# A pooled-values product as one stacked product of rounded halves, in an attention and mixture-of-experts block

**Profile.** How to read it: one execution, slowest core, us unless ns; L and a number is a source line. 1 busy time by engine, 2 the same in 40 slices (tenths; PEclk the granted TensorE clock), 3 DMA queues, 4 the chain that set the end, 5 groups by cost and what they waited for, 6 DMA issues and landing times.

```text
span 775.1 us, 14121 instructions
## 1 busy us (share of the span) xinstructions
PE 699.5 (90%) x3990; PEld 564.3 (73%) x3990; DVE 617.8 (80%) x1824; ACT 373.9 (48%) x1249; POOL 248.0 (32%) x327
## 2 busy tenths in 40 slices
PE   3989659799999999999999999999999999998976
PEld 0448547587878788787878787877777778887765
DVE  4559583578989898989898989898889898988774
ACT  1653326445555555555554545454545454545321
POOL 1547402122323232323242414142423233333222
PEclk9655758989999999999999999999999999999998
DMA  7523101100010101000101010100010001000000
GB/s 227 173 55 118 51 0 28 41 1 16 9 29 7 29 7 29 7 29 7 29 7 29 7 29 7 29 7 29 7 29 7 29 7 29 7 26 11 15 7 28
DMA packets 23317, 23.86 MB, mean 31 GB/s; under 512 B 2736, under 2 KB 20928, under 8 KB 23232
## 3 DMA queue, kind: packets, MB, share of 16 engines
q1 hardware_dynamic: 23296, 23.60, 10.5%
HBM read 18.79 MB, written 4.80 MB: 30 GB/s over the span
## 4 chain that ended last, share of the span: by engine, by line
PE 65%; DVE 15%; issue 8%; ACT 7%; POOL 2%; DMA 1%; DVEq 1%; SPq 0%; POOLq 0%; ACTq 0%
PE ps L521 18%; PE ps L522 17%; PE ps L523 17%; DVE pT_l L1523 2%; PE ps L704 2%; PE ps L554 2%; ACT probs L1064 2%; PE ps L555 2%; DMA both<-in_L_wmod_dram 1%; DVE nmax L1513 1%; ACT hf L1026 1%; PE ps L688 1%; PE ps L726 1%; POOL rs L463 1%; PE ps L782 1%
## 5 line engine op out<-in xcount | busy, mean ns | idle before, releaser
L521 PE MATMUL ps<-wgu_h,fh 128*128 128x512 f32 x320 | 135.6, 424 | 0.3 <-DVE shared L1601 0.3
L522 PE MATMUL ps<-wgu_l,fh 128*128 128x512 f32 x320 | 127.7, 399 | 0.0
L523 PE MATMUL ps<-wgu_h,fl 128*128 128x512 f32 x320 | 127.3, 398 | 0.0
L1064 ACT ACTIVATE probs<-ps,nmax 128x130 f32<-128x130 f32 x256 | 90.8, 369 | 52.5 <-DVE nmax L1513 52.5
L1101 ACT ACTIVATE both<-ps 128x256 f32<-128x256 f32 x160 | 59.2, 379 | 70.0 <-PE ps L523 70.0
L1610 DVE SCALAR_TENSOR_TENSOR prod<-both,w,ps 128x128 f32<-128x128 f32 x256 | 77.6, 345 | 9.9
L474 POOL TENSOR_TENSOR both<-both,prod 128x256 f32<-128x256 f32 x64 | 47.0, 734 | 107.5 <-DVE prod L1610 107.5
L1597 DVE SCALAR_TENSOR_TENSOR both<-both,ps 128x256 f32<-128x256 f32 x160 | 66.2, 414 | 8.5 <-ACT both L1101 5.2
L523 PEld LDWEIGHTS ps<-wgu_h,fl 128*128 128x128 f32 x320 | 61.1, 191 | 14.8
L521 PEld LDWEIGHTS ps<-wgu_h,fh 128*128 128x128 f32 x320 | 61.2, 191 | 9.7 <-DVE prod L1610 0.6
L522 PEld LDWEIGHTS ps<-wgu_l,fh 128*128 128x128 f32 x320 | 61.2, 191 | 8.2
(11 more groups left out here) (291 smaller groups left out, 1990.8 us busy)
## 6 DMA issues: line engine op xcount, KB each, us to landing
x<-in_L_attn_x_dram SPq DMA_DIRECT2D x4, 1024.0 KB, 7.6
out_dram<-x SPq DMA_DIRECT2D x32, 128.0 KB, 1.7
gate_a<-gates SPq DMA_DIRECT2D x16, 128.0 KB, 3.0
gate_f<-gates SPq DMA_DIRECT2D x16, 128.0 KB, 3.2
both<-in_L_wmod_dram SPq DMA_DIRECT2D x3, 512.0 KB, 7.4
both<-in_L_attn_Wo_dram SPq DMA_DIRECT2D x4, 256.0 KB, 3.8
both<-in_L_ffn_w_gate_dram SPq DMA_DIRECT2D x2, 512.0 KB, 3.9
both<-in_L_ffn_w_up_dram SPq DMA_DIRECT2D x2, 512.0 KB, 3.7
```

What stands on the lines that cost most here:

```text
L521: pe.matmul(out_, lh, rh, start=start, stop=False, **kw)
L522: pe.matmul(out_, lh, rl, start=False, stop=False, **kw)
L523: return pe.matmul(out_, ll, rh, start=False, stop=stop, **kw)
L1064: ins = act.activation(probs[:, h, :], ps[:, A0 + g % 3, NK * s:NK * s + NK], ACT.Exp, bias=nmax[:, h:h + 1], accum_out=psums[:, h:h + 1])
```

**Timings so far.**

- time, median of 3 runs (lowest to highest): 774.74 us (766.83 to 777.53)
- the profiled execution's own time: 776.89 us
- its span: 775.1 us
- TensorE busy: 699.5 us (90%)
- VectorE busy: 617.8 us (80%)
- ScalarE busy: 373.9 us (48%)
- GpSimd busy: 248.0 us (32%)
- mean granted TensorE clock: 0.933
- chain that ended last, by engine: PE 65%, DVE 15%, issue 8%, ACT 7%, POOL 2%

**Computes.**

```python
remote = Tq - LW                      # 256 - 128
pool = lambda a: jnp.concatenate([a[:, :, :remote].reshape(Bq, HKV, nblk, MB, a.shape[-1]).mean(axis=3),
                                  a[:, :, remote:]], axis=2)
k_sem2, k_geo2, v2 = (pool(k_sem), pool(k_geo), pool(v))
...
probs = jax.nn.softmax(scores, axis=-1)
out = jnp.einsum('bhqk,bhkd->bhqd', probs, v2)
return out @ Wo
...
x = x + ga * attn(h)
h = _layernorm(x, axis=-1) * (1 + cb) + sb
x = x + gb * ffn(h)
```

**Change tried.** The pooled probabilities are written three times side by side (96 columns), so that one transpose gives 96 rows. ScalarE copies these rounded into `ppT`, and VectorE replaces the last 32 rows with what the rounding left over. The pooled values are loaded three times into 96 rows of `upd`, ScalarE copies them rounded into `vw_r`, and GpSimd replaces the first 32 rows with what the rounding left over. One 96-row product of rounded operands takes the place of the 32-row product in fp32. The gated attention update is written back to its PSUM bank, and `kpool` and `vw_in` share the room of other tiles.

```diff
-        vwb = sb("vwb", [NP * H, D])
+        vw_r = sb("vw_r", [3 * NP * H, D], F32R)
...
-        pp = sb("pp", [P, NP, H])
-        ppT = sb("ppT", [NP * H, P])
+        pp = sb("pp", [P, 3 * NP * H])
+        ppT = sb("ppT", [3 * NP * H, P], F32R)
...
+        vw_in = upd[0:3 * NP * H, 0, :]
...
-                sp.dma_start(vwb[:], vw_dram[b].rearrange("k h n -> (k h) n")).then_inc(S["vw_ld"], 16)
+                sp.dma_start(vw_in, vw_dram[b].rearrange("(a k) h n -> a (k h) n", a=1).to_broadcast([3, NP * H, D])
+                             ).then_inc(S["vw_ld"], 16)
...
             sp.wait_ge(S["z_vw_st"], 64)
+            sp.wait_ge(S["z_rows"], 1)
             load_values(0)
-            sp.wait_ge(S["z_rows"], 1)
...
-                gp.tensor_tensor(pp[:, :, 8 * t:8 * t + 8].rearrange("p k h -> p h k"),
-                                 probs[:, 8 * t:8 * t + 8, P:NK], scale.to_broadcast([P, 8, NP]), ALU.mult)
+                for k in range(NP):
+                    gp.tensor_tensor(pp[:].rearrange("p (c k h) -> p c k h", c=3, k=NP)[:, :, k, 8 * t:8 * t + 8],
+                                     probs[:, 8 * t:8 * t + 8, P + k].unsqueeze(1).to_broadcast([P, 3, 8]),
+                                     rinv[:, 8 * t:8 * t + 8].unsqueeze(1).to_broadcast([P, 3, 8]), ALU.mult)
...
+            def pooled_values(b):
+
+                r = slice(0, NP * H)
+                gp.wait_ge(S["vw_hi"], b + 1)
+                gp.tensor_tensor(vw_r[r], vw_in[r], vw_r[r].bitcast(F32), ALU.subtract).then_inc(S["vw_lo"], 1)
...
                 if front:
                     keys_and_queries(b + 1)
+                if back:
+                    pooled_values(b)
                 if real(m0):
                     mix_sum(m0, 1, 3)
...
-                pe.transpose(ps[0:NP * H, AO, 256:384], pp[:].rearrange("p k h -> p (k h)"), ident
-                             ).then_inc(S["pp_ps"], 1)
+                pe.transpose(ps[0:3 * NP * H, AO, 256:384], pp[:], ident).then_inc(S["pp_ps"], 1)
...
-                pe.wait_ge(S["ppT_ready"], b + 1)
-                pe.wait_ge(S["vw_ld"], 16 * b + 16)
-                pe.matmul(ps[:, AO, 0:D], ppT[:], vwb[:], start=True, stop=False)
+                pe.wait_ge(S["ppT_lo"], b + 1)
+                pe.wait_ge(S["vw_lo"], b + 1)
+                pe.matmul(ps[:, AO, 0:D], ppT[:], vw_r[:], start=True, stop=False)
...
-                act.copy(ppT[:], ps[0:NP * H, AO, 256:384]).then_inc(S["ppT_ready"], 1)
+                act.copy(ppT[:], ps[0:3 * NP * H, AO, 256:384]).then_inc(S["ppT_hi"], 1)
+
+            def pooled_values(b):
+                act.wait_ge(S["vw_ld"], 16 * b + 16)
+                act.copy(vw_r[:], vw_in).then_inc(S["vw_hi"], 1)
...
                 if back:
                     split_probs(b, 0, 1)
+                if back and not first:
+                    pooled_values(b)
...
+            def pooled(b):
+
+                r = slice(2 * NP * H, 3 * NP * H)
+                ve.wait_ge(S["ppT_hi"], b + 1)
+                ve.tensor_tensor(ppT[r], ps[r, AO, 256:384], ppT[r].bitcast(F32), ALU.subtract
+                                 ).then_inc(S["ppT_lo"], 1)
...
-                ve.tensor_tensor(upd[:, 0, :], ps[:, AO, 0:D], gate_a[:], ALU.mult).then_inc(S["upd_ready"], 1)
+                ve.tensor_tensor(ps[:, AO, 0:D], ps[:, AO, 0:D], gate_a[:], ALU.mult).then_inc(S["upd_ready"], 1)
                 ve.wait_ge(S["upd_ready"], b + 1)
-                ve.tensor_tensor(x[:, 2 * b + 1, :], x[:, 2 * b + 1, :], upd[:, 0, :], ALU.add
+                ve.tensor_tensor(x[:, 2 * b + 1, :], x[:, 2 * b + 1, :], ps[:, AO, 0:D], ALU.add
                                  ).then_inc(S["x_mid"], 1)
...
                 if back:
                     add_first(b)
+                if back:
+                    pooled(b)
                 if real(m2):
                     f_coefficients(m2)
```

More of the change, by code:

```diff
@@ L94, in build @@
         mix = sb("mix", [P, NB])
-        kpool = sb("kpool", [P, B, 2, NP])
         kpz_h = sb("kpz_h", [P, B, 2, 2, NP], F32R)
@@ L128, in build @@
         pT_l = sb("pT_l", [P, 2, 512], F32R)
-        pp = sb("pp", [P, NP, H])
-        ppT = sb("ppT", [NP * H, P])
+        pp = sb("pp", [P, 3 * NP * H])
+        ppT = sb("ppT", [3 * NP * H, P], F32R)
+        kpool = pp[:, 0:B * 2 * NP].rearrange("p (b t k) -> p b t k", t=2, k=NP)
         oT_h = sb("oT_h", [P, 8, P], F32R)
@@ L220, in build @@
         lsc_exp lsc_done amp_d mix_done mask_done const_done q_scaled piece_hi piece_lo bn1 aggr1
-        stats_done rs_var rs_done a_nb a_xh a_ps a_mt a_post a_w a_s_ps a_s_sb a_sT_ps a_s_mt a_sum ht_hi ht_lo a_kps a_diag a_spread a_kp_ps a_kp
-        hp_hi hp_lo z_v_ps z_v_copied z_q_ps z_kp_ps z_chain z_exp z_row_ps z_rT z_rT_hi z_rT_lo z_vT_ps
-        z_vT z_vT_hi z_vT_lo z_rows_ps z_rows z_rows_st z_vw_ps z_vw z_vw_st z_zero gate_a_ld gate_f_ld
+        stats_done rs_var rs_done a_nb a_xh a_ps a_mt a_post a_w a_s_sb a_sT_ps a_s_mt a_sum ht_hi ht_lo a_kps a_diag a_spread a_kp_ps a_kp
+        hp_hi hp_lo z_v_ps z_v_copied z_q_ps z_kp_ps z_chain z_exp z_row_ps z_rT z_rT_lo z_vT_ps
+        z_vT z_vT_lo z_rows_ps z_rows z_rows_st z_vw_ps z_vw z_vw_st z_zero gate_a_ld gate_f_ld
         vw_ld row_ld xh_ready hT_ps hf_ready h_hi h_lo k_ps q_ps v_ps k_sem v_hi q_sem v_lo k_m q_m k_rot
         q_rot kT_ps qT_ps kpz kT_hi kT_lo qT_hi qT_lo s_ps nmax_ready exp_done rinv_ready p_ready pT_ps
-        pT_hi pT_lo o_ps oT_hi_r oT_lo_r pp_ps ppT_ready y_ps upd_ready x_mid f_bn f_var f_veps f_rs f_xh
+        pT_hi pT_lo o_ps oT_hi_r oT_lo_r pp_ps ppT_hi ppT_lo vw_hi vw_lo y_ps upd_ready x_mid f_bn f_var f_veps f_rs f_xh
         f_hT_ps f_hf f_hi f_lo l_ps lg_ready top_ready nm_ready take_ready rest_ready ex_ready coef_ready
@@ L1199, in body @@
                     split_v(b + 1)
+                if first:
+                    pooled_values(b)
                 if back:
@@ L1457, in z_split @@
                 rT2 = rT.rearrange("p j r b -> p j (r b)")
-                ve.tensor_copy(rT_h, rT2).then_inc(S["z_rT_hi"], 1)
-                ve.wait_ge(S["z_rT_hi"], 1)
+                ve.tensor_copy(rT_h, rT2).then_inc(S["z_rT"], 1)
+                ve.wait_ge(S["z_rT"], 2)
                 ve.tensor_tensor(rT_l, rT2, rT_h.bitcast(F32), ALU.subtract
@@ L1791, in _ @@
             ve.wait_ge(S["z_vT"], 1)
-            ve.tensor_copy(vT_h, vTf).then_inc(S["z_vT_hi"], 1)
-            ve.wait_ge(S["z_vT_hi"], 1)
+            ve.tensor_copy(vT_h, vTf).then_inc(S["z_vT"], 1)
+            ve.wait_ge(S["z_vT"], 2)
             ve.tensor_tensor(vT_l, vTf, vT_h.bitcast(F32), ALU.subtract
```

**Predicted.** TensorE was taken to bound the kernel, a middle turn being a relay between engines. Terms: -0.5 + 0.05 + 0.68 + 0.36 + 0.18 = +0.77 us a turn, 10.8 us over fourteen turns, 785 us; predicted 784 us, range 772 to 796.

**Effect.** Slower: a run takes 1.4% more time than it did.

The changed kernel takes 785.01 us (median of 14 runs, 778.06 to 786.2), the kernel before 774.85 us (14 runs, 766.56 to 777.53). The ratio is 1.0143, 95% interval 1.011 to 1.0175.

A forecast was written before the change was run, and what follows sets the result against it.

The forecast's parts named there:

- The product gives back 0.5 us a turn: Pooled values' product on TensorE: one rounded pass, about 0.12 us instead of 0.62, gives back 0.5 us a turn.
- VectorE's subtraction fits beside the copy and the nine products; 0.05 us: VectorE's new subtraction ahead of the pooled product fits beside the copy and TensorE's nine products; 0.05 us allowed.
- The values' subtraction makes the chain 0.68 us longer: GpSimd's new 256-column subtraction, between query addition and next sum, ahead of the second layer norm: chain grows about 0.68 us.
- Two operations of 48 elements, 0.36 us: GpSimd's pooled probabilities, ahead of their normalisation: two operations at 0.29 us each, 0.36 us more than now, counted in full.
- Half of that again in the second half, 0.18 us: Pooled probabilities on GpSimd, second half: half of the 0.36 us counted again, 0.18 us a turn.
- The update in PSUM counts as nothing: Keeping the gated attention update in PSUM was counted as no change in time.
- The strongest case against it: GpSimd's delays are taken up by slack behind them; only TensorE's 0.5 us counts, sixteen times, giving 767 us.

**Why the prediction was right in its number and wrong in part of its reasons.**

The forecast was 784 us, and 785.01 us were measured against 774.85. That the number came out is in part luck, as the sum below shows. **The main cause is two small subtractions that the change put in the wrong place of a queue.** GpSimd's subtraction of the pooled values (0.72 us) stands ahead of the second layer norm in every turn: moved to a place where GpSimd idles, it brings the kernel from 785.0 to 777.7 us. VectorE's subtraction for the pooled probabilities (0.29 us) stands behind an addition that in the first turn waits for rows coming back from DRAM, and TensorE now waits for both: moved ahead of that addition in the first turn alone, it brings the kernel to 780.4 us. With both moved it takes 773.0 us, 0.9956 of the kernel before run beside it (0.9916 to 0.9997).

Point by point, as the forecast put it:

- **"The product gives back 0.5 us a turn": right in the sum.** TensorE gains 0.46 us there in a middle turn. The product itself holds it for 0.35 us instead of 0.62, where 0.12 was forecast; the rest comes from the product behind it, 0.12 us instead of 0.32, which the forecast did not count.
- **"VectorE's subtraction fits beside the copy and the nine products; 0.05 us": right in the middle turns, and the step that failed in the first.** In a middle turn TensorE has nine products of the experts between the transpose and the pooled product, and the subtraction costs it nothing. In the first turn there are no experts yet, and ahead of the subtraction VectorE waits for the first tile's rows. That wait (3.54 us) was in the trace before, and idle time off the path; the change put it on the path. VectorE's gated attention update in the first turn, the operation that reads the projected attention, starts at 151.41 instead of 144.10 us, +7.31 us, of a span that grew by 8.0 us. The forecast had worked out one middle turn and multiplied it. It had no term for the load of the values either, which now brings three times the rows and goes out only when the first tile's rows are worked out: with the subtraction moved ahead, TensorE still waits 3.16 us for what follows from that load.
- **"The values' subtraction makes the chain 0.68 us longer": right in kind, too large.** GpSimd's sum behind it does start 0.68 us later, but the operation that waits for the layer norm falls back by 0.48 us, as 0.15 us of slack stood between the sum and the layer norm. The forecast read no gap there; in its own rows one operation ends at 481.86 and the next starts at 481.97, a gap of 0.11 us. Moving the subtraction gives 0.46 us a turn. This is the part of the reasons that held, and in thirteen turns the largest cost.
- **"Two operations of 48 elements, 0.36 us": too large.** Three copies of 8 heads are 24 elements. They take 0.44 us in all, 0.22 us more. With the copies alone in the kernel before, a middle turn takes 0.25 us more.
- **"Half of that again in the second half, 0.18 us": wrong, it cost nothing in a middle turn and the last turn gained.** There the later start of GpSimd's long operation lets VectorE's residual addition go first (0.42 us instead of 1.97). In a middle turn VectorE then waits 1.38 us for the next projection, by way of ScalarE's copy, so nothing is gained. In the last turn of attention there is none, and the turn falls from 36.84 to 33.51 us. About 1.2 of these 3.3 us are the clock of the one profiled execution of the kernel before: behind a wait of TensorE for this addition (2.33 us) it was granted 0.62 for 4 us, and with the same wait and a clock of 1.00 the turn took 35.64 us (the kernel before with nothing added but a wait in the first turn). The copies alone bring it to 34.44 us, another 1.2 us; about 0.9 us is left for the shorter product and the update in PSUM.
- **"The update in PSUM counts as nothing": the trace agrees.** The two operations take 0.43 and 0.42 us, as before.

A middle turn thus grew by 0.31 us, where 0.77 us was forecast: about +0.48 + 0.22 - 0.46, and some hundredths. The forecast's 10.8 us over the turns were 4.0 us in the trace; the first turn's 7.3 us, which it did not have, stood in for the rest, and the last turn gave back 3.3 us, which it did not have either. Two terms that the forecast lacked thus made up, by luck, for what it had too large. The strongest case against it, that slack behind GpSimd takes up the delays, did not come about: the 0.46 us of the move passes through to the end of the turn.

What stays open: how much of the first turn's 7.3 us reaches the end. By the runs the move of VectorE's subtraction gives 4.6 us; behind it the values' own way (their load, a rounding, a subtraction) still held TensorE for 3.16 us, and neither an earlier nor a smaller load was tried, as the values' tile shares its room with others. Turn 1 gave back about 1.4 us of the delay in the four other kernels whose first turn was late (34.7 us at a mean clock of 0.95, against 36.08 at 0.91 before), and only 0.3 us in the profiled execution of the changed kernel (35.79 us at 0.90); no run shows what decides it. Nor do the traces cover the whole loss: the profiled pair differs by 8.0 us and the medians by 10.2, and of the missing 2.2 us about 1.2 may be the lower clock in the last turn of the one profiled execution before.

**What to carry to other kernels.**

Before an operation is put into an engine's queue, look at what that queue waits for ahead of it, in each kind of turn: a wait off the path (here VectorE's 3.54 us for rows) comes onto the path as soon as something that another engine needs stands behind it. Cost the first and the last turn by themselves, and don't multiply a middle one. A short operation on an engine that is 32% busy is free only in that engine's idle stretches; the same 0.73 us cost 0.46 us a turn between two links of the chain and nothing six operations later.

**What the runs showed of the hardware that was not expected.**

- Which of two operations comes first, by a tenth of a microsecond, decides who pays. VectorE's addition of two SBUF operands took 1.97 to 2.10 us when GpSimd's long multiplication had started before it, and 0.42 to 0.47 us when it had itself started first; then GpSimd's took 2.09 to 2.17 instead of 1.90 us. The Trainium skill, "SBUF — State Buffer", section "Who interferes with whom", says that a VectorE instruction with two SBUF inputs contends with a GpSimd instruction that reads SBUF, and that the order of issue decides who blocks; the traces here agree. With 0.22 us more work on GpSimd, VectorE's addition in the last turn thus took 0.47 us instead of 2.10 and the turn 34.44 us instead of 35.64, compared at the same clock.
- A wait's price can be more than its length. TensorE stood from about 139.8 to 146.8 us in the first turn; the granted clock then was 0.50 for the next 13 products, and a 256-column product took 0.21 instead of 0.12 us. With the wait for the rows alone added to the kernel before, TensorE's output projection ran at 0.55 from 142.9 to 149.0 us. A wait does not always cost that: behind the same wait of 2.33 and 2.34 us in the last turn the granted clock was 0.62 over 4 us in one execution and 1.00 in the other.
- A 32-row fp32 product of 256 columns cost TensorE more than its own 0.62 us: the rounded product behind it took 0.32 us instead of 0.12. The rounded product with 96 rows took 0.35 us, and the one behind it 0.12.
